# Value summaries moved ahead in an attention front, and dense experts with Sinkhorn iterations over 27 steps on five engines

**Profiler page.** The page is one execution under the profiler, slowest core; times in us unless marked ns, Lnnn a source line. Parts: engine busy times, 40 slices in busy tenths (PEclk is TensorE's granted clock), DMA queues, the critical chain, the costliest instruction groups (busy, mean ns, idle before and its releaser), DMA issues. The chain is left out here.

```text
span 336.9 us, 4277 instructions; the slowest of 8 cores (330.5 to 336.9 us)
## 1 busy us (share of the span) xinstructions
PE 268.4 (80%) x1413; PEld 178.0 (53%) x1413; DVE 223.4 (66%) x616; ACT 127.7 (38%) x242; POOL 65.8 (20%) x74
## 2 busy tenths in 40 slices
PE   8876898999966667878799999675887998976840
PEld 3343798988743434545457664343554555433440
DVE  2677244799983998989878654594896562035751
ACT  1298016444521324343453223220125457714310
POOL 2100006245700570000000000057432211100200
PEclk9999678999999699999999999997897999979795
DMA  6988994000000000000000000047667000000001
GB/s 181 316 168 228 252 330 169 2 0 3 0 0 1 0 2 1 0 0 0 2 0 2 0 2 0 1 105 162 140 158 173 17 2 4 1 2 0 0 1 37
DMA packets 15547, 20.74 MB, mean 62 GB/s; under 512 B 3584, under 2 KB 9744, under 8 KB 15520
## 3 DMA queue, kind: packets, MB, share of 16 engines
q1 hardware_dynamic: 14160, 18.98, 21.2%
q10 hardware_dynamic: 1360, 1.45, 1.8%
HBM read 13.80 MB, written 0.26 MB: 42 GB/s over the span
## 5 line engine op out<-in xcount | busy, mean ns | idle before, releaser
L90 PE MATMUL bank<-ballast 128*128 128x512 bf16 x146 | 37.9, 413 | 1.4 <-POOL ballast L173 1.4
L807 PE MATMUL bank<-XT_high,own_w_high 128*128 128x512 f32 x64 | 35.3, 552 | 3.2 <-PEq L157 3.2
L869 ACT ACTIVATE own_ffn_silu<-bank 128x512 f32<-128x512 f32 x32 | 18.7, 597 | 44.7 <-PE bank L807 44.7
L1330 DVE TENSOR_REDUCE own_la_latent_peak<-bank 128x1 f32<-128x512 f32 (+3 forms) x44 | 26.8, 637 | 12.0 <-PE bank L1177 11.5
L817 PE MATMUL bank<-own_ffn_product,own_w_raw 128*128 128x512 f32 x64 | 33.8, 614 | 0.1
L1289 ACT ACTIVATE own_la_prob<-bank 128x512 f32<-128x512 f32 (+1 forms) x44 | 23.2, 559 | 16.2 <-PE bank L1199 10.5
L930 DVE TENSOR_TENSOR own_ffn_product<-own_ffn_silu,bank 128x512 f32<-128x512 f32 x32 | 21.7, 682 | 11.4 <-DVE XB L917 5.7
L1174 PE MATMUL bank<-own_la_stack 96*128 96x512 f32 (+3 forms) x64 | 21.0, 403 | 7.3 <-DMA own_la_stack<-own_la_parts 5.5
L90 PEld LDWEIGHTS bank<-ballast 128*128 128x128 bf16 x146 | 15.2, 106 | 20.0 <-issue 6.9
L807 PE MATMUL bank<-XT_high,own_w_low 128*128 128x512 f32 x64 | 25.7, 401 | 0.0
L807 PE MATMUL bank<-XT_low,own_w_high 128*128 128x512 f32 x64 | 25.5, 399 | 0.0
(11 more groups left out here) (322 smaller groups left out, 580.1 us busy)
## 6 DMA issues: line engine op xcount, KB each, us to landing
own_w_raw<-in_ffn_w SPq DMA_DIRECT2D x8, 768.0 KB, 15.9
own_la_stack<-own_la_parts SPq DMA_DIRECT2D x20, 128.0 KB, 2.6
own_la_stack<-Z SPq DMA_DIRECT2D x20, 128.0 KB, 2.4
X<-in_x SPq DMA_DIRECT2D x8, 256.0 KB, 6.8
w_wqT<-in_wqT SPq DMA_DIRECT2D x1, 512.0 KB, 7.0
w_wk<-in_wk SPq DMA_DIRECT2D x1, 512.0 KB, 5.9
w_wv<-in_wv SPq DMA_DIRECT2D x1, 512.0 KB, 7.3
w_wo<-in_wo SPq DMA_DIRECT2D x1, 512.0 KB, 7.8
```

What stands on the lines that cost most here:

```text
L90: self.nc.tensor.matmul(bank[:, :], self.ballast[:, 0:P], self.ballast[:, :], start=True, stop=True)
L807: last = nc.tensor.matmul(o[:, :], matrix[of_weight][:, e, c * P:(c + 1) * P], p.XT_parts[of_token][:, :], start=(i == 0), stop=(i == len( ...
L869: a(silu[n % 2][:, :], bank[n % PAIRS_UP * 2][:, :], ACT.Silu).then_inc(S["silued"], 1)
L1330: v.tensor_reduce(peak[:, heads[0]:heads[0] + n, t], bank[banks[j % len(banks)]][:, 0:n * nk].rearrange("p (h k) -> p h k", h=n), AX, ALU. ...
```

**Starting point.**

| | before |
|---|---|
| median of 3 runs, us | 337.17 (337.14 to 337.74) |
| profiled execution, span of the slowest core, us | 336.9 |
| spans of the 8 cores, us | 330.5 to 336.9 |
| TensorE busy | 268.4 us, 80% |
| VectorE busy | 223.4 us, 66% |
| ScalarE busy | 127.7 us, 38% |
| GpSimd busy | 65.8 us, 20% |

**Computes.**

```python
x = x + attn0(layernorm(x))      # 8 x 512 tokens, 16 heads; keys and values from 8 chunk summaries per batch
h = layernorm(x)                 # the stage of the dense experts
logits = h @ gate_W.T            # 4096 tokens, 8 experts
la = -logits / 0.05
for _ in range(20):              # Sinkhorn, over all tokens of all batches
    la = la - logsumexp(la, axis=-1)
    la = la - logsumexp(la, axis=-2)
pi = exp(la); top_idx = top_k(pi, 2)
y[e] = (silu(h @ W_gate[e].T) * (h @ W_up[e].T)) @ W_down[e].T     # F = 512, every expert on every token
x = x + sum_k y[top_idx[:, k]] * pi[:, k]
x = x + latent_attention(layernorm(x))
x = x + routed_experts(layernorm(x))    # 16 small experts
```

**Modification.** In the front the value summaries are projected behind the keys', placed on VectorE behind the keys, folded before the first score and turned after the second; filler matmuls stand in three places. In the experts gate and up get three PSUM banks each with semaphores of their own. The 19 iterations get positions in the steps (3.35, then 1.37 steps apart, 0.85 more behind each span) instead of one per step. The product matmul is turned round, so that tokens lie on the partitions and no transposes follow. Twelve products go to POOL, with up copied to SBUF by ScalarE. The mixes all stand behind the iterations. The column maximum of the first iteration goes over TensorE instead of POOL, and the scales of rows and columns lie in PSUM instead of SBUF. The diff, cut to its core:

```diff
-MIX_STEP = 23
 UP_EARLY = 2
-FIRST_STEP, PACE = 0, (1, 1)
+FIRST_TOTAL, PER_TOTAL, PER_ABSORB = 3.35, 1.37, 0.85
+BY_POOL, PICK_STEPS = 3, 4
 SPLIT_EARLY = B
...
             pe.wait_ge(p.weights_loaded, 16 * len(p.weights_a))
+            p.keep_running(bank[VALUES], 6)
...
             summaries("wk", KEYS)
+            summaries("wv", VALUES)
             pe.wait_ge(S["wq_folded"], 1)
             pe.wait_ge(S["placed"], 1)
             for j in range(PAIRS):
                 last = nc.tensor.matmul(quarter(QK, j), w["wqT"][:, j, :], w["kbd"][:, j, :], start=True, stop=True)
             last.then_inc(S["qk_folded"], 1)
-            summaries("wv", VALUES)
...
+            fold_values()
             for n in range(B + DEEP):
                 if n < B:
                     score(n)
                 if n == 1:
-                    fold_values()
-                if n == 2:
                     turn_values()
+                if n in (0, 1):
+                    p.keep_running(bank[SCORE[2]], 5)
...
+            take_values_back()
...
                 if n == 1:
-                    take_values_back()
-                if n == 2:
                     take_values()
...
+            place(1, bank[VALUES], w["bv"], vbd4)
             dve.wait_ge(S["qk_folded"], 1)
...
-                if n == 0:
-                    place(1, bank[VALUES], w["bv"], vbd4)
...
-        self.row, self.row_log, self.row_scale = (sb(k, [P, NT]) for k in ("row", "row_log", "row_scale"))
-        self.col, self.col_max, self.col_log, self.col_scale = (sb(k, [P, E0]) for k in ("col", "col_max", "col_log", "col_scale"))
-        self.total = p.bank[7][:, 64:64 + E0]
-        self.S = {k: p.sem(f"plan_{k}") for k in ("row_shifted", "row_exped", "row_summed", "row_logged", "col_peaked", "col_maxed", "col_shifted",
+        self.row, self.col, self.peak8, self.diagonal = sb("row", [P, NT]), sb("col", [P, E0]), sb("peak8", [E0, 1]), sb("diagonal", [E0, E0])
+        small = lambda first, n: p.bank[7][:, first:first + n]
+        self.total, self.col_scale, self.col_max = (small(64 + i * E0, E0) for i in range(3))
+        self.row_max, self.row_scale = (small(128 + i * NT, NT) for i in range(2))
+        self.row_log, self.col_log = sb("row_log", [P, NT])[:], sb("col_log", [P, E0])[:]
+        self.turned = p.bank[7][0:E0, 256:256 + P]
...
+        self.at = [FIRST_TOTAL + PER_TOTAL * i + PER_ABSORB * sum(i >= int(n) for n in ends[:-1]) for i in range(self.iterations)]
...
             v.tensor_reduce(self.col[:, :], self.columns(la), AX, ALU.max).then_inc(S["col_peaked"], 1)
+            dve.wait_ge(S["col_turned"], i + 1)
+            c.link(v.tensor_reduce(self.peak8[:, :], self.turned, AX, ALU.max))
+            v.tensor_scalar(self.diagonal[:, :], self.p.ident[0:E0, 0:E0], self.peak8[:, 0:1], 1.0 / SHARE, ALU.mult, ALU.mult).then_inc(S["col_spread"], 1)
...
-    def pool_maxima(self, pool):
+    def pe_maxima(self, pe):
+
+        t = self.nc.tensor
         for i in range(self.GUARDED):
-            pool.wait_ge(self.S["col_peaked"], i + 1)
-            self.nc.gpsimd.partition_all_reduce(self.col_max[:, :], self.col[:, :], P, RMAX).then_inc(self.S["col_maxed"], 1)
+            pe.wait_ge(self.S["col_peaked"], i + 1)
+            t.transpose(self.turned, self.col[:, :], self.p.ident[:, :]).then_inc(self.S["col_turned"], 1)
+            pe.wait_ge(self.S["col_spread"], i + 1)
+            t.matmul(self.col_max, self.p.share[0:E0, :], self.diagonal[:, :], start=True, stop=True).then_inc(self.S["col_maxed"], 1)
...
-    STEPS, RING, LAG, PAIRS_UP, Y = E0 * FC, 4, 3, 3, 6
-    silu, product = [sb(f"silu{i}", [P, T]) for i in range(2)], [sb(f"product{i}", [P, T]) for i in range(RING)]
-    yT, xn = p.Z[:].rearrange("p n d -> p (n d)").rearrange("p (e t) -> p e t", e=E0), p.x4
+    STEPS, RING, LAG, DEEP = E0 * FC, 4, 3, 3
+    GATE, UP, Y = (0, 1, 2), (3, 4, 5), 6
+    silu, product = [sb(f"silu{i}", [P, T]) for i in range(DEEP)], [sb(f"product{i}", [P, T]) for i in range(RING)]
+    raised = [sb(f"raised{i}", [P, T]) for i in range(2)]
+    y, xn = p.Z[:].rearrange("p (e t) d -> p e t d", e=E0), p.x4
...
-    hooks = {}
-    if plan:
-        for i in range(plan.iterations):
-            hooks.setdefault(min(FIRST_STEP + i * PACE[0] // PACE[1], STEPS - 1), []).append(i)
...
-    mix_at = {}
-    for i in range(E0):
-        mix_at.setdefault(max(MIX_STEP + i, (i + 1) * FC + LAG), []).append(i)
+
+    by_pool = [n for n in range(STEPS - 1) if n % BY_POOL == BY_POOL - 1 or n >= STEPS - PICK_STEPS]
+
+    def wait_product(eng, n):
+
+        if n in by_pool:
+            eng.wait_ge(S["multiplied_by_pool"], by_pool.index(n) + 1)
+        else:
+            eng.wait_ge(S["multiplied"], n + 1 - sum(m < n for m in by_pool))
+
+    totals = {}
+    for i, at in enumerate(plan.at if plan else ()):
+        totals.setdefault((int(at), int(at % 1 * 3)), []).append(i)
...
+            def open_gate(n):
+
+                if plan and n % FC == 0:
+                    pe.wait_ge(p.w1_split, 2 * (n // FC) + 1)
+                if n >= DEEP:
+                    pe.wait_ge(S["silued"], n - DEEP + 1)
+                wide(gate, bank[GATE[n % DEEP]], n, "gated")
+
             def widen(n):
 
-                e, c, k = n // FC, n % FC, n % PAIRS_UP
-                if plan and c == 0:
-                    pe.wait_ge(p.w1_split, 2 * e + 2)
-                if n >= PAIRS_UP:
-                    pe.wait_ge(S["multiplied"], n - PAIRS_UP + 1)
-                for matrix, o in ((gate, bank[2 * k]), (up, bank[2 * k + 1])):
-                    for i, (of_weight, of_token) in enumerate(SPLIT):
-                        last = nc.tensor.matmul(o[:, :], matrix[of_weight][:, e, c * P:(c + 1) * P], p.XT_parts[of_token][:, :],
-                                                start=(i == 0), stop=(i == len(SPLIT) - 1))
-                last.then_inc(S["upped"], 1)
+                if plan and n % FC == 0:
+                    pe.wait_ge(p.w1_split, 2 * (n // FC) + 2)
+                if n - DEEP in by_pool:
+                    pe.wait_ge(S["raised"], by_pool.index(n - DEEP) + 1)
+                elif n >= DEEP:
+                    wait_product(pe, n - DEEP)
+                wide(up, bank[UP[n % DEEP]], n, "upped")
 
...
-                pe.wait_ge(S["multiplied"], n + 1)
+                wait_product(pe, n)
                 if c == 0 and e:
                     pe.wait_ge(S["y_taken"], e)
-                nc.tensor.matmul(bank[Y][:, :], down[:, e, c, :], product[n % RING][:, :], start=(c == 0), stop=(c == FC - 1)).then_inc(S["narrowed"], 1)
-
-            def turn(e):
-
-                pe.wait_ge(S["y_taken"], e + 1)
-                if e:
-                    pe.wait_ge(S["mixed"], e)
-                elif plan:
-                    pe.wait_ge(plan.S["logged"], len(plan.SPANS))
                 for t in range(TT):
-                    last = nc.tensor.transpose(bank[TURN][:, t * P:(t + 1) * P], yT[:, e, t * P:(t + 1) * P], p.ident[:, :])
-                last.then_inc(S["y_turned"], 1)
+                    last = nc.tensor.matmul(bank[Y][:, t * P:(t + 1) * P], product[n % RING][:, t * P:(t + 1) * P], down[:, e, c, :],
+                                            start=(c == 0 and t == 0), stop=(c == FC - 1 and t == TT - 1))
+                last.then_inc(S["narrowed"], 1)
...
             for n in range(STEPS):
+                open_gate(n)
+                add_up(n, 0)
                 widen(n)
-                if plan and n == 1:
-                    p.keep_running(bank[Y], 16)
-                for i in range(plan.GUARDED if plan and n == 1 else 0):
-                    plan.pe_total(pe, i)
-                for i in hooks.get(n - 1, ()):
-                    plan.pe_total(pe, plan.GUARDED + i)
+                if plan and n == DEEP - 1:
+                    plan.pe_maxima(pe)
+                    p.keep_running(bank[Y], 4)
+                    for i in range(plan.GUARDED):
+                        plan.pe_total(pe, i)
+                    p.keep_running(bank[Y], 8)
+                add_up(n, 1)
                 if n >= LAG:
                     narrow(n - LAG)
-                for e in mix_at.get(n, ()):
-                    turn(e)
-            for i in hooks.get(STEPS - 1, ()):
-                plan.pe_total(pe, plan.GUARDED + i)
+                add_up(n, 2)
             for n in range(STEPS - LAG, STEPS):
                 narrow(n)
-            for e in sum((es for n, es in mix_at.items() if n >= STEPS), []):
-                turn(e)
...
-                a(yT[:, e, :], bank[Y][:, :], ACT.Copy).then_inc(S["y_taken"], 1)
...
+                a(y[:, e], bank[Y][:, :].rearrange("p (t d) -> p t d", t=TT), ACT.Copy).then_inc(S["y_taken"], 1)
...
             for n in range(STEPS):
-                act.wait_ge(S["upped"], n + 1)
-                if n >= 2:
-                    act.wait_ge(S["multiplied"], n - 1)
```

(177 more changed lines are left out.)

8 lines of the change are left out of this document (4 added, 4 removed).

**Outcome.** The edit saved 5.3% of the run time.

| | before | after |
|---|---|---|
| median, us | 337.46 (337.14 to 337.76) | 319.63 (318.45 to 320.56) |
| profiled execution, span of the slowest core, us | 336.9 | 317.7 |
| start of the experts, median of 8 cores, us | 97.57 | 92.14 |
| experts, to the statistics of the next norm, median of 8 cores, us | 109.89 | 95.46 |
| from there to the first matmul of the mixed latent queries, median, us | 9.57 | 11.99 |

The ratio is 0.9466, with a 95% interval from 0.9434 to 0.9497. The last three lines are starts of instructions in the profiled executions, taken on each core by itself, and the median of what they give.

What follows compares the result with a forecast made beforehand. TensorE's queue order was taken to decide the front, VectorE to bound the experts' iterations and TensorE the steps after them. The sum was 337.2 - 8 (front) - 11 (experts) = 318 us, between 310 and 328.

Steps and rivals of the forecast that it cites:

- The two limits side by side: Experts: spread over 27 steps, VectorE's and TensorE's limits coincide; about 11 us TensorE idle time, with turns about 16.
- What is given back in the experts: Experts: mixes (9.0 us) behind the last iteration and POOL disturbing VectorE cost part; 11 of 16 us left.
- Twelve products off VectorE: Experts: twelve of 32 products leave VectorE, at 682 ns each, about 8 us.
- The narrowing and the turns: Experts: turns of 4.9 us leave TensorE; narrowing with four short matmuls costs it about as much as before.
- The front: Attention front: most of the 3.52 us value projection and VectorE's 4.92 us wait before fourth-batch scores go; 8 us taken.

**Why the prediction held in its time, and where its terms were off.**

The main cause of the 17.8 us (337.46 to 319.63, ratio 0.9466) lies in the experts. They shrank from 109.89 to 95.46 us, by 14.4 us on the median core, because TensorE works through while VectorE iterates. Between 118 and 168 us it is busy for 49.89 of 50 us; before, in the stretch from 145 to 162 us, for 14.21 of 17 us. With the iterations put back to one step apart, the first at step 4, TensorE was busy for 43.85 of the same 50 us and the experts took 102.81 us on the four cores that kept full clock in that run. With the scales of the iterations put back to SBUF they took 102.20 us. Either of the two loses about half of the gain. The parts depend on each other, so their shares aren't to be added up. The separate banks, the turned product matmul and the column maximum over TensorE were not run alone; their shares are not shown.

Windows of the whole stage on a core near the median, before (core 6) and after (core 0): its first 28 us, the iterations behind them, and the rest up to the statistics of the norm (stretch, its length, busy us of PE, PEld, DVE, ACT and POOL, granted clock, DMA share, GB/s):

```profile
97.16:125.16 28.00, 20.17 (x70) 12.52 (x72) 21.23 (x43) 7.51 (x14) 11.41 (x11) 0.82 0.00 1
125.16:179.16 54.00, 45.78 (x168) 28.20 (x167) 47.16 (x116) 24.96 (x40) 0.00 (x0) 1.00 0.00 0
179.16:207.10 27.94, 27.20 (x114) 17.84 (x114) 15.99 (x47) 8.58 (x14) 0.00 (x0) 1.00 0.00 1
```

```profile
92.22:120.22 28.00, 25.35 (x144) 19.98 (x144) 21.44 (x48) 11.75 (x22) 9.01 (x9) 1.00 0.00 1
120.22:170.22 50.00, 49.87 (x312) 43.54 (x311) 41.39 (x94) 28.70 (x48) 14.57 (x12) 1.00 0.01 1
170.22:187.67 17.45, 13.49 (x73) 9.88 (x71) 15.38 (x54) 6.09 (x10) 2.03 (x2) 0.90 0.00 0
```

TensorE's idle time was 7.83, 8.22 and 0.74 us in the three stretches and is 2.65, 0.13 and 3.96 us, and its busy time fell by 4.5 us (93.2 to 88.7), with the granted clock of the first stretch at 1.00 instead of 0.82.

- **The two limits side by side: right, and larger than forecast.** The forecast carried TensorE's idle time through the iterations, 11 us, added the removed turns of the experts' results, 5 us, and called 16 us the most that could go. The mechanism is the one that the trace shows, but 13.3 us of idle time went and 4.5 us of busy time, 17.8 us in this stage alone before what came back. The idle time was carried from a stretch in the middle. The first 28 us, which also hold the first iteration with its column maximum on POOL (VectorE waits 3.25 us for it), had idled for 7.83 us.
- **What is given back in the experts: too large.** 5 us of the 16 were left for the mixes behind the last iteration and for POOL's disturbance of VectorE. 3.2 us came, TensorE's added idle time in the last stretch. The mixes came as told: from the last total (172.26 us) to the statistics of the norm (188.89 us) VectorE has the last absorbing span (it closes a group of four or five iterations with ScalarE), the selection, the mixes and one product. The disturbance stayed out of the scalings. The forecast said that scales in PSUM should soften it; all 34 scalings with them took 420 to 422 ns, with POOL busy for 25.7 us in the stage, while with the scales in SBUF the longest took 1,561 ns and the kernel 325.25 us. It is left in the selection, where one instruction with two SBUF inputs took 1.20 instead of 0.19 us beside POOL's last product; with all products on VectorE the way from the selection to the statistics was 13.71 instead of 14.73 us.
- **Twelve products off VectorE: worth half of what was named.** The forecast named about 8 us of relief for VectorE. With all products on VectorE the kernel took 323.92 us, and the experts 4.1 us more, but TensorE stayed full in the iterations (49.91 of 50 us): VectorE had the time there. 2.5 us arose between the last iteration and the selection, where three of the products stood, and 2.6 us before the end of the iterations, where POOL's splits then also ran in one piece beside the first of them, so that the share of the products themselves is not shown; 1.0 us came back in the selection.
- **The narrowing and the turns.** Four short matmuls cost TensorE about as much as the one long one, as told: eight records from 120.64 us, and the next matmul 0.81 us later; before, two records from 188.03 us, and the next matmul 0.86 us later. The turns' 4.9 us are gone from TensorE.
- **The front: right mechanism, mis-sized for most cores.** 8 us were forecast for values that are projected earlier and for the wait before the fourth batch's scores. VectorE's wait of 4.92 us went, the value projection went from 3.52 to 1.95 us, and the fourth batch's scores came 6.9 us earlier (60.06 to 53.20). The experts start 5.4 us earlier on the median core (97.57 to 92.14) and 7.3 us earlier on the last (100.4 to 93.14). The 3.52 us were those of the three cores whose granted clock was 0.50 for some 8 us there; four of the eight cores had projected the values in 1.90 us before the change. The wait was put down to the turned values, for which TensorE stood 1.38 us; the scores behind them took 1.92 us at a low clock (0.57 from 57 to 61 us), against 1.05 us at full clock. And a wait before the third batch's scores grew from 0.62 to 2.70 us. With the front alone changed the kernel took 331.61 against 338.5 us, 6.9 us less.
- **What no term had.** Behind the experts TensorE stands 5.38 us before the turn of the normalised tokens: the twenty fillers now run out while VectorE still mixes. The granted clock is 0.50 from 194 to 200 us, the lower of its two levels, and the stretch from the norm's statistics to the mixed latent queries takes 11.99 instead of 9.57 us, 2.4 us given back. With 42 fillers it takes 9.57 us again, and the kernel 316.96 us.

The sum by the median core is -5.4 - 14.4 + 2.4 = -17.4 us; the forecast had -8 - 11 = -19. The front came smaller, the experts' gain larger, and the clock behind them was not in the sum. That the total came within 1.6 us of the forecast is partly luck: these misses cancelled.

**What to carry to other kernels.**

Where one engine bounds the first part of a stage and another the second, spread the first one's work until both end together, and check with the windows that the second really is full. Then look at what is left between the spread work and the end of the stage, for that is worth moving to another engine; in the middle, relief for an engine that has time bought nothing here (TensorE was busy for 49.9 of 50 us with the products on either engine). Read a time on more than one core before it goes into a sum: the projection that took 3.52 us on the slowest core took 1.90 us on half of the cores. A chain that waits for a copy on a third engine can undo the spreading: with the copy behind two table loads the same pace cost 8.3 us more. And fillers that keep the clock up have to be counted anew when the wait that they cover gets longer.

**What the runs showed of the hardware that was not expected.**

A float32 tensor_tensor on VectorE with 256 columns takes 420 ns with its broadcast operand in PSUM and 424 ns undisturbed with it in SBUF, so PSUM costs the scaling nothing here, and beside POOL it is the only one of the two that keeps its time (422 against 1,561 ns at most). The reciprocals that write the scales take 361 and 214 ns to PSUM, and 353 and 205 ns to SBUF. The Trainium skill, "SBUF — State Buffer", section "Who interferes with whom", says that a VectorE instruction with two SBUF inputs contends with a GpSimd instruction that reads SBUF, and one with at most one SBUF input, outside the two-port modes, does not. The trace agrees on both halves, with the numbers above. The rule also shows in the changed kernel where no scale is involved. Two lines of its timeline, in the selection:

```profile
176.66 1.27 POOL L930 TENSOR_TENSOR own_ffn_product<-own_ffn_silu,own_ffn_raised 128x512 f32<-128x512 f32 x1 [4.44 <-ACT own_ffn_raised L903]
176.76 1.20 DVE L761 SCALAR_TENSOR_TENSOR own_ffn_first<-own_ffn_place,own_ffn_first 128x32 f32<-128x32 f32 x1
```

A 32-column instruction with both inputs in SBUF, 0.19 us a round earlier, takes 1.20 us under the last of POOL's products, and ends with it.
